# A Mamba block and a routed FFN on one core: the tail between the last scan and the late expert tiles is rebuilt

**Trace summary.** One profiled execution on the slowest core, in us unless ns is written; L12 is line 12 of the kernel. 1 busy time (PEld: TensorE's weight loads), 2 busy tenths in 40 slices (PEclk: granted clock), 3 DMA queues, 4 the chain that ended last, 5 costly groups with the idle time before them and its releaser, 6 DMA issues. The chain is left out here.

```text
span 354.7 us, 4451 instructions
## 1 busy us (share of the span) xinstructions
PE 222.8 (63%) x1034; PEld 114.6 (32%) x1034; DVE 286.1 (81%) x519; ACT 217.3 (61%) x494; POOL 234.3 (66%) x149
## 2 busy tenths in 40 slices
PE   3984575564885666796575427161426556999990
PEld 2422121101321143231043004130004445999980
DVE  0403879999999999999999999999992546688762
ACT  5568529979459979558977444532410425788771
POOL 0300459999999989989999989784780041334443
PEclk9996599755798665598876557555555559899997
DMA  6408990085273194175067166000004458589810
GB/s 165 124 7 222 222 257 11 9 187 169 59 195 101 19 211 136 59 198 128 10 131 225 60 162 166 0 0 1 15 15 144 193 152 266 192 239 299 286 44 7
DMA packets 26314, 45.12 MB, mean 127 GB/s; under 512 B 3608, under 2 KB 9990, under 8 KB 26289
## 3 DMA queue, kind: packets, MB, share of 16 engines
q1 hardware_dynamic: 24096, 41.89, 43.2%
q0 software_dynamic: 1472, 2.40, 2.1%
q10 hardware_dynamic: 720, 0.56, 0.6%
HBM read 24.61 MB, written 3.90 MB: 80 GB/s over the span
## 5 line engine op out<-in xcount | busy, mean ns | idle before, releaser
L1468 POOL TENSOR_TENSOR cs<-s_sb,c_rep 128x1024 f32<-128x1024 f32 x63 | 147.5, 2355 | 43.8 <-DVE s_sb L1142 42.3
L952 ACT ACTIVATE dA_ps<-delta_x,a_neg 128x512 f32<-128x512 f32 x128 | 86.2, 684 | 51.2 <-DVE s_sb L1142 45.9
L1142 DVE TENSOR_TENSOR_SCAN s_sb<-dA_ps,carry,dbu 128x512 f32<-128x512 f32 x64 | 77.2, 1263 | 0.1
L1142 DVE TENSOR_TENSOR_SCAN s_sb<-dA_ps,dbu 128x512 f32<-128x512 f32 x64 | 73.8, 1204 | 0.8 <-ACT dA_ps L952 0.3
L720 PE MATMUL y_ps<-cs,const_sb 128*32 128x512 f32 x256 | 48.8, 845 | 17.7 <-POOL cs L1468 9.8
L1118 DVE TENSOR_TENSOR dbu<-du_x,b_ps 128x1536 f32<-128x1536 f32 (+1 forms) x31 | 56.7, 1830 | 2.2 <-PE b_ps L702 2.2
L1507 POOL DMA_INDIRECT out<-late,cs x23 | 22.6, 983 | 39.6 <-DVE late L1356 39.3
L702 PE MATMUL b_ps<-bc_parts,selb 96*128 96x512 bf16 x32 | 16.0, 501 | 46.0 <-DVE dbu L1118 44.6
L598 PE MATMUL m_ps<-hT,w_uk 128*128 128x512 f32 x64 | 33.5, 653 | 4.4 <-ACT res_raw L863 4.4
L1456 POOL TENSOR_TENSOR dbu<-du_x,b_rep 128x512 f32<-128x512 f32 x25 | 31.8, 1271 | 0.6 <-DMA du_x<-early 0.6
L1479 POOL DMA_INDIRECT xs_dram<-rows,pos x16 | 15.7, 982 | 22.5 <-DVE pos L1201 18.3
(11 more groups left out here) (176 smaller groups left out, 383.8 us busy)
## 6 DMA issues: line engine op xcount, KB each, us to landing
early<-in_w_pack SPq DMA_DIRECT2D x23, 515.0 KB, 4.6
delta_x<-early SPq DMA_DIRECT2D x32, 256.0 KB, 4.9
du_x<-early SPq DMA_DIRECT2D x32, 256.0 KB, 4.9
b_rep<-bc_dram SPq DMA_DIRECT2D x16, 256.0 KB, 3.2
c_rep<-bc_dram SPq DMA_DIRECT2D x16, 256.0 KB, 3.4
cs<-xs_dram SPq DMA_DIRECT2D x23, 65.0 KB, 3.4
x_sb<-in_x SPq DMA_DIRECT2D x4, 256.0 KB, 3.4
xs_dram<-zrow ACTq DMA_DIRECT2D x4, 130.0 KB, 3.7
```

What stands on the lines that cost most here:

```text
L952: A(dA_ps[:, G % DA_RING, :], delta_x[:, h, e, :], ACT.Exp, scale=a_neg[:, n:n + 1]).then_inc(s_dA_ready, 1)
L1142: V.tensor_tensor_scan(s_sb[:, G % S_RING, :], dA_ps[:, G % DA_RING, :], dbu[:, b % 2, e, :], init, ALU.mult, ALU.add).then_inc(s_scan_don ...
L1468: G_.tensor_tensor(cs[:, o:o + 2, :], s_sb[:, i:i + 2, :], c_rep[:, q, :].unsqueeze(1).to_broadcast([P, 2, T]), ALU.mult).then_inc(s_cs_po ...
```

**Timings so far.**

| what | us |
|---|---|
| median of 3 runs (lowest to highest) | 357.81 (355.03 to 359.34) |
| the profiled execution's own time / its span | 356.69 / 354.7 |
| busy: VectorE / GpSimd / TensorE / ScalarE | 286.1 / 234.3 / 222.8 / 217.3 |
| last scan ends, from the start of the span | 262.6 |
| last gate starts | 268.7 |
| last scatter is issued | 287.6 |
| last matmul ends | 346.5 |
| mean granted TensorE clock | 0.728 |

**Reference program.**

```python
# attention part
h = x * rsqrt(mean(x * x) + eps) * norm_w
u, res = split(h @ in_w)                      # 128 -> 2 x 256
u = silu(causal_conv4(u) + conv_b)
dt, Bm, Cm = split(u @ x_proj_w)
delta = softplus(dt @ dt_w + dt_b)
s_t = exp(delta_t * A) * s_(t-1) + delta_t * u_t * B_t      # a scan over 1024 steps
y = sum_n(s * C) + u * D
attn = (y * silu(res)) @ out_w + x
x1 = layernorm(x + attn)
# routed FFN
aff = x1 @ centroids.T                        # 8 experts
eid = argmax(aff)
alpha = sigmoid(sum(x1 * centroids[eid]))
xln = layernorm(x1) * ln_g[eid] + ln_b[eid]
ffn = relu(xln @ w1[eid] + b1[eid]) @ w2[eid] + b2[eid]
out = layernorm(x1 + (x1 + alpha * ffn))
```

**Patch.**

- The affinities come from a projection that is computed transposed (`mT`: twice x plus the output projection) against centred centroids; the largest one is then scaled by each token's own rsqrt of the variance (`scale_top`). Before, the normalised rows were transposed (`x1T`).
- The expert is picked with a reduction, a comparison, a product with descending numbers, a second reduction and a comparison, in place of max and max_index per tile.
- Rows are sent already normed for the FFN. The row has a third extra column: the row's epsilon for the last norm; alpha is scaled by a ratio for each token. The input statistics and norms of the 23 tiles (`in_stats`, `in_rstd`, `in_norm`) go, and tiles are transposed straight from the loaded rows.
- The five early tiles are woven in around the end of the scans and the last chunk's routing, with their own place in PSUM; their rows and weights are loaded in the last chunk. Loaded rows lie over the buffers of the convolution, not over `cs`.
- The zero rows are filled in the last chunk, behind the counts of the first three, 6 x 128 rows for each expert in place of 2 x 128, and ahead of the early rows in the queue of the SP engine. Before, they were filled after the last count, half of them by ScalarE's queue.
- The last product of C and state on VectorE reads C from PSUM, where a matmul (`c_fill`) replicates it, not from `c_rep`.
- Half of the last state sum, of the output projection and of the transposed projection is split off.

```diff
 # queue of SP
-            sp.wait_ge(s_ysum_done, NB)
+            sp.wait_ge(s_fill_ready, 1)
+            for k in (0, 4):
+                fill_rows(sp, registers(SP, fill_row, k, E * REGION - FILL * P))
 ...
+            sp.wait_ge(s_res_ready, NCH)
             for k in range(NE):
                 load_rows(k, row_of[k])
+            for e in range(NE4):
+                sp.wait_ge(s_dl_in[1][e], 16 * NCH)
+                sp.wait_ge(s_dx_in[1][e], 16 * NCH)
+            for k in range(NE):
                 load_weights(k, expert_of[k])
-            sp.wait_ge(s_fill_ready, 1)
-            fill_rows(sp, registers(SP, fill_row, 0, E * REGION - 2 * P))
 # TensorE: the transposed projection
+                    for j in range(TT):
+                        mm(m_ps[:, 1, j * P:(j + 1) * P], x_sb[:, TT * g + j, :], twice[:], start=(j == 0), stop=False, skip_group_check=True)
+                last = mm(m_ps[:, 1, :], w_out[:, h, :], yg[:, buf(g), h, :], start=False, stop=(h == H - 1), skip_group_check=True)
-                    mm(m_ps[:, 1, AFF + j * E:AFF + (j + 1) * E], x1T[:, j * P:(j + 1) * P], cent[:], start=True, stop=True)
+                    mm(m_ps[:, 1, AFF + j * E:AFF + (j + 1) * E], mT[:, j * P:(j + 1) * P], cent_c[:], start=True, stop=True)
 # TensorE: the pieces of the last chunk (steps 25 to 29: parts of the last chunk itself)
-            pieces_last = [(8, -1, out_fill), (14, -1, x1T_fill), (17, -1, aff_fill), (20, -1, rank_fill)]
+            pieces_last = [(7, -1, out_fill), (8, -1, mT_fill), (11, -1, aff_fill), (14, -1, rank_fill), (25, 0, lambda g: out_half(g, 0)),
+                           (26, 0, lambda g: mT_half(g, 0)), (29, 0, lambda g: c_fill())]
 # TensorE: behind the scan loop
-            for b in range((NG - SUM_LAG - NE4) // NE4 + 1, NB):
-                state_sum(b)
-            for at, ahead, piece in pieces_last:
-                if ahead == -1:
-                    piece(NCH - 1)
-            count_fill()
+            last = NCH - 1
             ffn_T(0)
+            state_sum(NB - 2)
+            ffn_up_early(0)
             ffn_T(1)
-            for k in range(NS + 1):
+            state_sum(NB - 1, range(0, NE4 // 2))
+            ffn_up_early(1)
+            ffn_down(0)
+            state_sum(NB - 1, range(NE4 // 2, NE4))
+            ffn_T(2)
+            mT_half(last, 1)
+            out_half(last, 1)
+            aff_fill(last)
+            ffn_up_early(2)
+            ffn_T(3)
+            rank_fill(last)
+            count_fill()
+            ffn_down(1)
+            ffn_up_early(3)
+            ffn_T(4)
+            ffn_down(2)
+            ffn_up_early(4)
+            ffn_down(3)
+            ffn_down(4)
+            ffn_T(NE)
+            ffn_T(NE + 1)
+            for k in range(NE, NS + 1):
                 if k < NS:
                     ffn_up(k)
-                if k >= 1:
+                if k > NE:
                     ffn_down(k - 1)
                 if k + 2 < NS:
                     ffn_T(k + 2)
 # VectorE
-                V.tensor_tensor(cs[:, o:o + 2, :], s_sb[:, i:i + 2, :], c_rep[:, q, :].unsqueeze(1).to_broadcast([P, 2, T]),
+                V.tensor_tensor(cs[:, o:o + 2, :], s_sb[:, i:i + 2, :], b_ps[:].unsqueeze(1).to_broadcast([P, 2, T]),
 ...
-            stats(NCH - 1)
-            shift(NCH - 1)
-            for m in range(PAIRS_E):
-                in_stats(m)
-            for k in range(NE):
-                in_norm(k)
-            route_tokens(NCH - 1)
-            make_alpha(NCH - 1)
-            rank_tokens(NCH - 1)
+            last = NCH - 1
+            out_z(0)
+            stats(last)
+            best_of(last)
+            shift(last)
+            pick_expert(last)
+            scale_top(last)
+            rank_tokens(last)
+            make_alpha(last)
 # GpSimd, behind the scan loop
+            pool.wait_ge(s_filled, 16 * E)
+            ratio(NCH - 1)
             send_rows(NCH - 1)
```

More of the change, by code:

```diff
@@ L58 @@
 AFF = 64
+SCAL = 128
 FJ = F // P
-ROW = D_MODEL + 2
+ROW = D_MODEL + 3
 W_ROW = 2 * F + FJ + 2
@@ L180, in fused_mamba_routed_ffn @@
         rows = sb("rows", [P, NT, ROW])
[L181 to L184, removed]
+        xh = rows[:, :, 0:D_MODEL]
+        mT = sb("mT", [P, T])
+        q = sb("q", [P, TT])
+        t1 = sb("t1", [P, TT])
+        al_r = sb("al_r", [P, TT])
+        lnw = sb("lnw", [P, TT])
+        s1 = sb("s1", [P, TT])
+        rh = sb("rh", [P, TT])
+        top = sb("top", [P, TT])
+        is_top = sb("is_top", [P, TT, E])
+        key = sb("key", [P, TT, E])
+        first = sb("first", [P, TT])
         onehot = sb("onehot", [P, NT, E], BF16)
@@ L317, in fused_mamba_routed_ffn @@
         s_x1_ready = sem("x1_ready")
-        s_x1T_ps = sem("x1T_ps")
-        s_x1T_ready = sem("x1T_ready")
+        s_cen_ready = sem("cen_ready")
+        s_cent_ps = sem("cent_ps")
+        s_cent_ready = sem("cent_ready")
+        s_mT_ps = sem("mT_ps")
+        s_mT_ready = sem("mT_ready")
+        s_lnw_ready = sem("lnw_ready")
+        s_s1_ready = sem("s1_ready")
+        s_q_ready = sem("q_ready")
+        s_t1_ready = sem("t1_ready")
+        s_rh_ready = sem("rh_ready")
+        s_epsr_ready = sem("epsr_ready")
+        s_c_ps = sem("c_ps_filled")
+        s_al_r_ready = sem("al_r_ready")
         s_aff_ps = sem("aff_ps")
         s_top_ready = sem("top_ready")
-        s_topi_ready = sem("topi_ready")
+        s_top_ps = sem("top_ps")
+        s_is_top_ready = sem("is_top_ready")
+        s_key_ready = sem("key_ready")
+        s_first_ready = sem("first_ready")
         s_onehot_ready = sem("onehot_ready")
@@ L393, in fill_rows @@
             for row in rows_of_fill:
[L394 removed]
+                eng.dma_start(xs_dram[bass.ds(row, FILL * P), :].rearrange("(p a) d -> p a d", a=FILL), zrow[:]).then_inc(s_filled, 16)
         def place(b):
@@ L642, in x1T_fill, with cent_fill @@
[L642 to L655, removed]
-                    mm(m_ps[:, 1, AFF + j * E:AFF + (j + 1) * E], x1T[:, j * P:(j + 1) * P], cent[:], start=True, stop=True)
+            def cent_fill():
+                pe.wait_ge(s_cen_ready, 1)
+                pe.wait_ge(s_small_in, 16)
+                mm(dA_ps[:, 1, 0:E], cen[:], cent, start=True, stop=True).then_inc(s_cent_ps, 1)
@@ new lines, in out_half @@
+            def out_half(g, h):
+                pe.wait_ge(s_yg_ready, H * g + h + 1)
+                if h == 0:
+                    pe.wait_ge(s_x_twice, g + 1)
+                for j in range(TT):
+                    last = mm(m_ps[:, 0, j * P:(j + 1) * P], yg[:, buf(g), h, j * P:(j + 1) * P], w_out[:, h, :],
+                              start=False, stop=(h == H - 1), skip_group_check=True)
+                if h == H - 1:
+                    last.then_inc(s_out_ps, 1)
+            def out_fill(g):
+                for h in range(H):
+                    out_half(g, h)
@@ new lines, in mT_half @@
+            def mT_half(g, h):
+                pe.wait_ge(s_yg_ready, H * g + h + 1)
+                if h == 0:
+                    pe.wait_ge(s_dt_parts, min(2 * (g + 3), 2 * NCH))
+                    if g == NCH - 1:
+                        pe.wait_ge(s_early, 1)
+                    if g > 0:
+                        pe.wait_ge(s_rank_ready, g)
+                        pe.wait_ge(s_t1_ready, g)
+                    for j in range(TT):
+                        mm(m_ps[:, 1, j * P:(j + 1) * P], x_sb[:, TT * g + j, :], twice[:], start=(j == 0), stop=False, skip_group_check=True)
+                last = mm(m_ps[:, 1, :], w_out[:, h, :], yg[:, buf(g), h, :], start=False, stop=(h == H - 1), skip_group_check=True)
+                if h == H - 1:
+                    last.then_inc(s_mT_ps, 1)
@@ L657, in aff_fill, with mT_fill @@
+            def mT_fill(g):
+                for h in range(H):
+                    mT_half(g, h)
+            def aff_fill(g):
+                pe.wait_ge(s_mT_ready, g + 1)
+                for j in range(TT):
+                    mm(m_ps[:, 1, AFF + j * E:AFF + (j + 1) * E], mT[:, j * P:(j + 1) * P], cent_c[:], start=True, stop=True)
                 last = mm(m_ps[:, 1, AFF + TT * E:AFF + 2 * TT * E], ones_b[0:1, :], iota_b[:].rearrange("p t e -> p (t e)"),
@@ L702, in b_fill, with c_fill @@
                 mm(b_ps[:], selb[:, q, :], bc_parts[:, buf(g), :], start=True, stop=True).then_inc(s_b_ps, 1)
+            def c_fill():
+                pe.wait_ge(s_dbu_dve, n_dbu_dve(NB))
+                mm(b_ps[:], selb[:, NQ, :], bc_parts[:, buf(NCH - 1), :], start=True, stop=True).then_inc(s_c_ps, 1)
             def y_clear():
@@ L715, in state_sum @@
                     pe.wait_ge(s_y_du, b // NQ + 1)
[L716 to L719, removed]
+                c = 2 * b + (es[-1] + 2) // 2
+                pe.wait_ge(s_cs_pool, n_cs_pool(c))
+                if n_cs_dve(c) > 0:
+                    pe.wait_ge(s_cs_dve, n_cs_dve(c))
+                for e in es:
```

(157 more changed lines are left out.)

234 lines of the change are left out of this document (106 added, 128 removed).

**Estimate beforehand.** VectorE's scans bound the kernel until 262 us, then a serial tail ending in a TensorE-bound loop. Terms 3 - 5.5 - 2 - 3.5 - 3.3 = -11.3 took 357.8 to 346.5 us, range 340 to 353.

**Effect.** The edit saved 3.9% of the run time.

The changed kernel takes 343.53 us (342.89 to 345.50) against 358.57 us (355.03 to 359.78) for the kernel before in the same comparison: a ratio of 0.9605, with an interval of 0.9525 to 0.9686. The profiled execution took 343.58 us, its span is 341.8 us.

A forecast was written before the change was run, and what follows sets the result against it.

The forecast's parts named there:

- From gate to positions 14.8 us become 9.: Last gate to end of positions: normalising, transposing and five input norms leave the path, 14.8 to about 9, gain 5.5 us.
- The fills leave the scatter: 2 of its 5.7 us.: Landing of the last scatter: zero fills leave its neighbourhood, gaining 2 of its 5.7 us.
- From landing to the first late transpose 7.6 us become about 4: Landing to tile 5's transpose: rows sent normed leave one row load and its issue, gain about 3.5 us.
- The early tiles leave the loop behind the first late transpose: 3.3 us.: Behind tile 5's transpose: one up-projection and two down-projections of early tiles go ahead, gain 3.3 us.
- The weave ahead of the last state sum costs 3 us.: TensorE before the last half state sum: two early up-projections and one down-projection, partly hidden, charged 3 us.
- the shorter product with C: Last product with C, reading PSUM while GpSimd works: may be shorter than 3.85 us, not counted in the sum.
- the scan phase: Until 262 us scans on VectorE set the time; the change was said to leave them alone.
- The other side: First woven tile: larger fills delay early rows and weights, TensorE stands some 15 us, about 362 us; slower had 0.06.

The follow-up runs named there:

- five parts put back: Changed kernel with early tiles behind routing, late tiles' norms, affinities behind normalisation, fills behind last count, and last C product from c_rep put back: 362.64 us.

**Why the prediction was right.**

I forecast 346.5 us, 340 to 353, by 11.3 us off the tail, the time behind the last scan. The kernel went from 358.57 to 343.53 us; the two profiled spans differ by 12.9 us, 11.7 of them in the tail. That the sum came so close is in part luck: two of its gains were 2.1 and 2.3 us too small, two were 0.6 and 1.4 too large, and a cost of 2.0 was missing; together they leave 0.4.

The main cause is that normalising no longer stands between the last gate and the affinities by which the tokens are routed. From gate to positions 14.8 us became 7.0; with that one dependency put back they took 12.4, and the kernel 348.53 us in place of 343.53, with 4.2 us more in the tail, the most of any part. Of these 5.4 us, 4.4 are the wait for the norm; the rest lies behind it, where the granted clock fell to 0.50. The next largest change stands between the landing of the rows and the first late tile, 7.6 us before and 2.0 after. Rows sent already normed explain 3.0 us of it: with the norms of the late tiles put back that stretch took 5.0. The rest of it stays open, and the tail grew by 1.9 us only (that kernel took 349.18 us, but 3.1 us of the rise lie ahead of the end of the scans). The fills put back alone made the tail 2.0 us longer. With the weave undone alone (the five early tiles behind the routing) it was 1.3 us longer, and the median 3.2.

Step by step:

- "From gate to positions 14.8 us become 9." They became 7.0. The direction and the reason were right; the term was mis-sized. It left out the granted clock, which was 0.50 in that stretch before and 0.94 to 1.00 after. The projection matmuls behind the gate took 2.03 us (1.12 and 0.91); with five parts put back, at a granted clock of 0.55, the same ones took 3.75 (2.08 and 1.67). So the clock makes some 1.7 of the missing 2.3 us, an estimate from these rows. The weave alone did not bring that clock: with it undone the granted clock was 0.97 there, behind state sums that followed one another almost without a gap. Nor is the norm wholly off the path: VectorE makes its shift between finding the largest affinity and comparing with it, and stands for 0.53 us until ScalarE has the scale.
- "The fills leave the scatter: 2 of its 5.7 us." The landing fell to 4.3 us, and with the fills back it was 6.4. Right in size.
- "From landing to the first late transpose 7.6 us become about 4", one row load and its issue. They became 2.0: the first row was there 1.9 us after its issue began. Mis-sized by 2 us.
- "The early tiles leave the loop behind the first late transpose: 3.3 us." The time from there to the end shortened by 1.9 only. A new wait of 2.1 us, for the weights of tile 9, stands in it, while the DMA engines are 0.98 busy. That this wait took the rest is read from the trace and was not tried; with the weave undone, which has no such wait but one of 1.7 us for ScalarE, this time was 1.1 us shorter.
- "The weave ahead of the last state sum costs 3 us." The gate starts 9.0 us behind the last scan, not 6.0. The number is right by luck: undone, the gate starts after 4.1, so the weave costs 4.9, and the shorter product with C (1.22 us, not 3.85), which the forecast didn't count, gives back 1.9 of them; without the weave the last sum waits for GpSimd's last product instead.
- What the sum lacked: alpha. The positions are ready and the scatter still comes 2.3 us later, since ScalarE works on woven tiles first. With alpha moved ahead of them the scatter came 1.7 us earlier and the tail was 1.5 us shorter. And the scan phase was 1.2 us shorter, which I took as unchanged; the last section has the likely reason, a wait that comes and goes by chance.
- The other side, early tiles stalled by late weights behind the larger fills, did not come (the 15 us that it was given come from no row): ScalarE waited 2.3 us for the first tile's weights, until 259.7, still ahead of the state sum at 261.1, and the later woven tiles did not wait for theirs.

Open stays how much each part is worth beside the others. Put back one by one, four of them add up to 9.4 us of the 11.7; put back together with the product from `c_rep` they cost 17.4, more than the whole change brought. The product from PSUM, the split sums and the new way of picking the expert were not put back alone. With the five parts back, gate to positions took 13.6 us, so what stayed of the change is worth about 1.2 of the 14.8 there.

**What to carry to other kernels.**

In a serial tail, ask of every step whether the next one needs its result or only a scale of it: an argmax over affinities doesn't change with a positive factor for each token, so the norm can run beside the routing. Work woven into such a tail is neither free nor lost: it delays what stands behind it on the same engine (here the gate by 4.9 us and alpha by 1.7), and pays only if its other place is worse. Putting parts back one by one gives what each is worth in that company, not shares that add up.

**What the runs showed of the hardware.**

A tiny VectorE instruction with two SBUF inputs can wait for several microseconds while GpSimd computes. In the kernel before, a scale of 4 numbers per partition took 2.78 us in the last chunk. VectorE's timeline, then GpSimd's, of the kernel before:

```profile
223.56 2.78 DVE L1177 SCALAR_TENSOR_TENSOR nmr<-mv,rstd 128x4 f32<-128x4 f32 x1
```

```profile
222.76 1.26 POOL L1456 TENSOR_TENSOR dbu<-du_x,b_rep 128x512 f32<-128x512 f32 x1
223.99 2.33 POOL L1468 TENSOR_TENSOR cs<-s_sb,c_rep 128x1024 f32<-128x1024 f32 x1
```

It ends at 226.34, when the second of two GpSimd instructions in a row ends (226.32); the same instruction took 0.14 us elsewhere in that trace. In the changed kernel it took 0.30 us at that place, and with the norms of the late tiles back 3.11 us:

```profile
224.44 3.11 DVE L1323 SCALAR_TENSOR_TENSOR nmr<-mv,rstd 128x4 f32<-128x4 f32 x1
```

```profile
223.95 1.27 POOL L1640 TENSOR_TENSOR dbu<-du_x,b_rep 128x512 f32<-128x512 f32 x1
225.18 2.33 POOL L1652 TENSOR_TENSOR cs<-s_sb,c_rep 128x1024 f32<-128x1024 f32 x1
```

Here too it ends with GpSimd's second instruction (227.55 and 227.51). The next scan starts 3.6 us later than in the changed kernel, 2.8 of them from this wait, and 3.1 are left at the end of the scans: that is why this kernel's time can't be read as the price of the norms. Whether a second GpSimd instruction passes is chance as far as these traces show: in the six other profiled kernels, the changed one among them, the same instruction at the same place took 0.22 to 0.77 us, the rest of one GpSimd instruction. So some us of a scan phase come and go without a change to its code. The last product with C shows the wait too. From `c_rep` in SBUF it took 3.85 us and ended 1.09 us after GpSimd's last instruction (timeline of the kernel before):

```profile
258.48 6.96 POOL L1468 TENSOR_TENSOR cs<-s_sb,c_rep 128x1024 f32<-128x1024 f32 x3
```

With one input in PSUM it took 1.22 us (261.45 to 262.67) while GpSimd worked until 263.40.

The Trainium skill, "SBUF — State Buffer", section "SBUF: two separate sides", says that VectorE instructions with two SBUF inputs and GpSimd instructions that read SBUF share a pair of ports as an exclusive lock, held for the whole instruction of whichever comes first. The trace agrees with the lock, 2.78 us against 0.14. Beyond the lock, in two of these eight traces the waiting instruction was passed over by a second GpSimd instruction that began after it.
